# Windowed attention in a six-layer stack: the mix computed already turned, similarities on row halves, probabilities divided before the mix

**Trace summary.** The page is one execution under the profiler, slowest core; times in us unless marked ns, Lnnn a source line. Parts: engine busy times, 40 slices in busy tenths (PEclk is TensorE's granted clock), DMA queues, the critical chain, the costliest instruction groups (busy, mean ns, idle before and its releaser), DMA issues. The chain is left out here.

```text
span 2085.4 us, 52503 instructions
## 1 busy us (share of the span) xinstructions
PE 1863.5 (89%) x20373; PEld 1362.1 (65%) x20373; DVE 1667.8 (80%) x2496; ACT 1373.8 (66%) x2231; POOL 1209.2 (58%) x996
## 2 busy tenths in 40 slices
PE   4176679999999999998999999999999999999994
PEld 2144446777776767776777776777766777677774
DVE  7986578888887888887888887888887888888874
ACT  3033457777776777776777776777776777777763
POOL 2214376666666666665566664666666666666641
PEclk7588999999999999999999999999999999999997
DMA  0002022222222222222223222223222222222220
GB/s 26 11 0 84 1 57 65 65 59 76 72 69 65 62 59 76 64 71 72 52 60 84 72 61 59 59 62 87 72 52 68 60 79 72 63 72 53 60 60 21
DMA packets 95123, 124.23 MB, mean 60 GB/s; under 512 B 27916, under 2 KB 42192, under 8 KB 94928
## 3 DMA queue, kind: packets, MB, share of 16 engines
q1 hardware_dynamic: 94928, 121.55, 23.0%
HBM read 20.03 MB, written 1.05 MB: 10 GB/s over the span
## 5 line engine op out<-in xcount | busy, mean ns | idle before, releaser
L1427 POOL TENSOR_TENSOR local_roped<-local_roped,local_turned 128x1024 f32<-128x1024 f32 x192 | 454.1, 2365 | 166.0 <-DVE local_roped L1484 150.9
L1420 POOL TENSOR_TENSOR local_turned<-local_normed,local_tables 128x512 f32<-128x512 f32 x384 | 500.4, 1324 | 0.1
L1418 POOL TENSOR_TENSOR local_hold_p<-all_zero 128x1 f32<-128x1 f32 x192 | 117.5, 612 | 470.0 <-DVE local_normed L1478 464.4
L1107 PE MATMUL psum<-front_wqkv,local_xs_t 128*128 128x512 f32 x768 | 370.3, 605 | 1.5 <-DVE local_probs L1526 0.8
L1472 DVE TENSOR_REDUCE local_sums<-local_squares 128x16 f32<-128x1024 f32 x192 | 233.3, 1215 | 167.3 <-ACT local_squares L1313 167.3
L1351 ACT COPY front_k_t<-psum 64x1024 f32<-64x1024 f32 x192 | 193.1, 1006 | 102.7 <-PE psum L1120 101.6
L1484 DVE TENSOR_TENSOR local_roped<-local_normed,local_tables 128x1024 f32<-128x1024 f32 x192 | 238.5, 1242 | 12.4 <-DVE local_normed L1478 4.2
L1116 PE MATMUL psum<-front_wqkv,local_xs_t 128*128 128x512 f32 x384 | 201.0, 605 | 52.3 <-DVE local_hid_t L1489 42.8
L1478 DVE TENSOR_TENSOR local_normed<-psum,local_rnorm 128x1024 f32<-128x1024 f32 x192 | 231.0, 1203 | 9.5 <-ACT local_rnorm L1320 9.5
L1388 ACT COPY local_q_t<-psum 128x1024 f32<-128x1024 f32 x96 | 97.2, 1013 | 208.9 <-PE psum L1120 208.9
L1313 ACT ACTIVATE local_squares<-psum 128x1024 f32<-128x1024 f32 x192 | 196.4, 1023 | 56.7 <-PE psum L1107 54.4
(11 more groups left out here) (207 smaller groups left out, 3224.4 us busy)
## 6 DMA issues: line engine op xcount, KB each, us to landing
front_v_span<-local_v_rows SPq DMA_DIRECT2D x576, 128.0 KB, 2.4
front_v_span<-local_v_rows SPq DMA_DIRECT2D x380, 64.0 KB, 2.0
front_wqkv<-in_L_ffn_Wqkv SPq DMA_DIRECT2D x18, 512.0 KB, 3.6
front_wo<-in_L_ffn_Wo SPq DMA_DIRECT2D x6, 512.0 KB, 4.8
front_w<-in_L_ffn_W SPq DMA_DIRECT2D x6, 341.0 KB
rwkv_xin<-in_L_attn_x SPq DMA_DIRECT2D x2, 512.0 KB, 4.1
all_rotary<-in_rotary SPq DMA_DIRECT2D x1, 1024.0 KB, 6.3
out<-final_y SPq DMA_DIRECT2D x2, 512.0 KB, 3.2
```

The costliest lines, as they stand in the source:

```text
L1107: mm = pe.matmul(dst[:, c:c + 512], xs_t[:, t.s, 0:P], wqkv[:, part * INNER + c:part * INNER + c + 512], start=True, stop=True)
L1420: pool.tensor_tensor(heads(turned[:])[:, :, half:half + HALF], heads(normed[:, which, t.s, :])[:, :, HALF - half:HEAD_DIM - half], tab[:, ...
L1427: pool.tensor_tensor(roped[:, which, t.s, :], roped[:, which, t.s, :], turned[:], ALU.add).then_inc(roped_done, 1)
```

**Starting point.**

- time, median of 3: 2081.84 us (2081.66 to 2084.26)
- the profiled execution: 2087.21 us, span 2085.4 us
- PE busy: 1863.5 us, 89% of the span
- PEld (weight loads) busy: 1362.1 us, 65%
- DVE busy: 1667.8 us, 80%
- ACT busy: 1373.8 us, 66%
- POOL busy: 1209.2 us, 58%
- granted TensorE clock, mean: 0.961 of full speed

**Reference program.**

```python
def attn_layer(x, Wqkv, qs, ksc, Wo):
    q, k, v = heads of x @ Wqkv
    q, k = rotary(l2norm(q) * qs), rotary(l2norm(k) * ksc)
    out = local_attention(q, k, v)
    return out @ Wo

def local_attention(q, k, v):          # bq: windows of 32; bk2, bv2: 64 keys and values each
    sim = jnp.einsum('bhwie,bhwje->bhwij', bq, bk2) * QK_SCALE
    sim = jnp.where(mask, -jnp.finfo(sim.dtype).max, sim)
    attn = jax.nn.softmax(sim, -1)
    out = jnp.einsum('bhwij,bhwje->bhwie', attn, bv2)
```

**Change tried.** The mix makes its output with the head's elements on the partitions: the block-diagonal values (128 columns) are stationary and 32 columns of turned probabilities are streamed. The result is what the projection out takes, so the transposes of the mixed tile go, and ScalarE copies the product from PSUM to the projection's input. The division by the sum is done on the probabilities in SBUF, before they are turned. The similarities take each head by itself, 64 rows and 64 key columns, two heads in the two row halves of the array; the key tile has no zeros any more, and one copy of 128 partitions fills it instead of two of 64. The values' tile has its two heads beside each other. q_t, probs_t and o_t have two buffers. The order of the step changes on all engines but SyncE.

```diff
-        self.k_t = st.sbuf("k_t", [P, 2, PAIRS, 2, WINDOW + P])
-        self.v_span = st.sbuf("v_span", [P, 2, WINDOWS, 2, PAIRS * HEAD_DIM])
+        self.k_t = st.sbuf("k_t", [P, 2, PAIRS, WINDOW + P])
+        self.v_span = st.sbuf("v_span", [P, 2, WINDOWS, PAIRS, 2, HEAD_DIM])
...
+                halves = slice(0, P // 2), slice(P // 2, P)
+
+                def head(t, c, e):
+
+                    return t[:, e * 512 + c * HEAD_DIM:e * 512 + (c + 1) * HEAD_DIM]
...
-                            mm = pe.matmul(sim_ps[rows, c * 2 * SPAN:(c + 1) * 2 * SPAN], q_t[:, c, rows],
-                                           k_t[:, t.s, c, :, w * WINDOW:w * WINDOW + SPAN],
-                                           start=False, stop=(c == PAIRS - 1), skip_group_check=True)
+                            for e, half in enumerate(halves):
+                                mm = pe.matmul(head(sim_ps, c, e)[rows], q_t[half, t.s, c, rows],
+                                               k_t[half, t.s, c, w * WINDOW:w * WINDOW + SPAN],
+                                               start=False, stop=(c == PAIRS - 1), skip_group_check=True)
...
-                def mix(t, pairs):
-
-                    for c in pairs:
+                def claim(dst, column, start):
+
+                    pe.matmul(dst[:, 0:1], consts.ident_b[:], column, start=start, stop=start, skip_group_check=True)
+
+                def mix(t, chunks):
+
+                    for c in chunks:
                         for w in range(WINDOWS):
                             rows = slice(w * WINDOW, (w + 1) * WINDOW)
-                            mm = pe.matmul(kv_ps[rows, c * P:(c + 1) * P], probs_t[:, c, rows],
-                                           v_span[:, t.s, w, :, c * HEAD_DIM:(c + 1) * HEAD_DIM], start=True, stop=True)
+                            mm = pe.matmul(kv_ps[:, c * P + w * WINDOW:c * P + (w + 1) * WINDOW],
+                                           v_span[:, t.s, w, c].rearrange("p e d -> p (e d)"), probs_t[:, t.s, c, rows], start=True, stop=True)
                     mm.then_inc(mix_psum, 1)
-
-                def turn_mixed():
-                    for c in range(PAIRS):
-                        mm = pe.transpose(turn_ps[:, c * P:(c + 1) * P], mixed[:, c * P:(c + 1) * P], consts.ident[:])
-                    mm.then_inc(ot_psum, 1)
...
-                        for e in range(2):
-                            rows = slice(e * HEAD_DIM, (e + 1) * HEAD_DIM)
-                            mm = act.copy(k_t[rows, p1.s, :, e, WINDOW:], turn_ps[rows].rearrange("p (c k) -> p c k", c=PAIRS))
-                        mm.then_inc(kt_ready, 1)
+                        act.copy(k_t[:, p1.s, :, WINDOW:], turn_ps.rearrange("p (c k) -> p c k", c=PAIRS)).then_inc(kt_ready, 1)
...
+                    if t:
+                        act.wait_ge(mix_psum, 2 * t.N + 2)
+                        act.copy(o_t[:, t.s], kv_ps.rearrange("p (c k) -> p c k", c=PAIRS)).then_inc(ot_ready, 1)
...
+                    if t:
+                        dve.wait_ge(total_inv, t.N + 1)
+                        dve.tensor_tensor(heads(probs[:, t.s, :]), heads(probs[:, t.s, :]), by_head(total[:, t.s, :]),
+                                          ALU.mult).then_inc(probs_normed, 1)
...
-                        dve.tensor_tensor(heads(mixed[:]), heads(kv_ps), by_head(total[:, t.s, :]), ALU.mult).then_inc(mixed_done, 1)
```

More of the change, by code:

```diff
@@ L934, in local_stage @@
         turned = st.sbuf("turned", [P, INNER])
-        q_t = st.sbuf("q_t", [P, PAIRS, P])
+        q_t = st.sbuf("q_t", [P, 2, PAIRS, P])
         v_rows = st.sbuf("v_rows", [P, 2, 2, PAIRS * HEAD_DIM])
@@ L939, in local_stage @@
         total = st.sbuf("total", [P, 2, HEADS])
-        probs_t = st.sbuf("probs_t", [P, PAIRS, P])
-        mixed = st.sbuf("mixed", [P, INNER])
-        o_t = st.sbuf("o_t", [P, PAIRS, P])
+        probs_t = st.sbuf("probs_t", [P, 2, PAIRS, P])
+        zero_b = st.sbuf("zero_b", [P, 1], BF16)
+        o_t = st.sbuf("o_t", [P, 2, PAIRS, P])
         stats = st.sbuf("stats", [P, 2, 2, 6])
@@ L956, in local_stage @@
          qt_psum, qt_ready, kt_psum, kt_hist, kt_ready, v_psum, v_ready, v_moved0, v_moved1, v_kept0, v_kept1, sim_psum, top_done, sim_sub, exp_done,
-         total_done, total_inv, pt_psum, pt_ready, mix_psum, mixed_done, ot_psum, ot_ready, wo_psum, wo_added) = st.sems(
+         total_done, total_inv, pt_psum, pt_ready, mix_psum, probs_normed, ot_ready, wo_psum, wo_added) = st.sems(
             "tables_done "
@@ L961, in local_stage @@
             "qt_psum qt_ready kt_psum kt_hist kt_ready v_psum v_ready v_moved0 v_moved1 v_kept0 v_kept1 sim_psum top_done sim_sub exp_done "
-            "total_done total_inv pt_psum pt_ready mix_psum mixed_done ot_psum ot_ready wo_psum wo_added")
+            "total_done total_inv pt_psum pt_ready mix_psum probs_normed ot_ready wo_psum wo_added")
         (shift_psum, stats_done, aggr_done, var_done, rstd_done, xn_done, xnt_psum, xnt_ready, up_psum,
@@ L974, in local_stage @@
         by_head = lambda t: t.rearrange("p (h o) -> p h o", o=1).to_broadcast([P, HEADS, HEAD_DIM])
+        halved = lambda t: t.rearrange("p (e c d) -> p e c d", e=2, d=HEAD_DIM)
+        by_parity = lambda t: t.rearrange("p (c e d) -> p e c d", e=2, d=HEAD_DIM)
+        by_pair = lambda t: t.rearrange("p (c d) -> p c d", c=PAIRS)
         K, Q = 0, 1
@@ L1039, in keep_values @@
                     for e in range(2):
-                        sp.dma_start(v_span[e * SPAN:e * SPAN + WINDOW, t.s, 0, e, :],
-                                     v_rows[P - WINDOW:P, t.s, e, :]).then_inc(v_kept[t.s], 16)
+                        sp.dma_start(v_span[e * SPAN:e * SPAN + WINDOW, t.s, 0, :, e, :],
+                                     by_pair(v_rows[P - WINDOW:P, t.s, e, :])).then_inc(v_kept[t.s], 16)
                 def move_values(t):
@@ L1048, in move_values @@
                             n = WINDOW if w == 0 else SPAN
-                            sp.dma_start(v_span[(e + 1) * SPAN - n:(e + 1) * SPAN, t.s, w, e, :],
-                                         v_rows[(w + 1) * WINDOW - n:(w + 1) * WINDOW, t.s, e, :]).then_inc(v_moved[t.s], 16)
+                            sp.dma_start(v_span[(e + 1) * SPAN - n:(e + 1) * SPAN, t.s, w, :, e, :],
+                                         by_pair(v_rows[(w + 1) * WINDOW - n:(w + 1) * WINDOW, t.s, e, :])).then_inc(v_moved[t.s], 16)
                 def both(t):
@@ L1161, in project_out @@
                     for c in range(PAIRS):
-                        mm = pe.matmul(small_ps[:, 0:DIM], o_t[:, c, :], wo[:, c, :], start=(c == 0), stop=(c == PAIRS - 1))
+                        mm = pe.matmul(small_ps[:, 0:DIM], o_t[:, t.s, c, :], wo[:, c, :], start=(c == 0), stop=(c == PAIRS - 1))
                     mm.then_inc(wo_psum, 1)
@@ L1175, in step @@
                             pe.wait_ge(qt_ready, p1.N + 1)
[L1176 to L1179, removed]
+                        elif m1:
+                            pe.wait_ge(pt_ready, m1.N + 1)
                         up((0, 1), up_psum)
+                    if p2:
+                        if m1:
+                            pe.wait_ge(ot_ready, m1.N + 1)
+                        elif p1:
+                            pe.wait_ge(k_normed, p1.N + 1)
+                        project(p2, 1, kv_ps, wk_loaded, k_psum)
+                    if m2:
+                        if pair(m4):
+                            pe.wait_ge(xn_done, 4 * m4.M + 4)
+                        elif p2:
+                            pe.wait_ge(xst_ready, p2.N + 1)
+                        elif pair(m5):
+                            pe.wait_ge(ffn_added, TILES + m5.M)
+                        pe.wait_ge(ot_ready, m2.N + 1)
+                        project_out(m2)
                     if p1:
@@ L1201, in step @@
                         turn_qk(p1, K, kt_psum)
[L1202 to L1208, removed]
                         pe.wait_ge(v_ready, 2 * p1.N + 1)
                         values(p1, 1)
-                    if m1:
-                        pe.wait_ge(mixed_done, m1.N + 1)
+                        if p2:
+                            pe.wait_ge(q_normed, p2.N + 1)
+                        elif t:
+                            pe.wait_ge(sim_sub, t.N + 1)
+                        onto_mask(p1)
+                    if t:
                         if p1:
@@ L1216, in step @@
                             pe.wait_ge(hid_done, 3 * m6.M + 3)
[L1217 to L1225, removed]
+                        pe.wait_ge(probs_normed, t.N + 1)
+                        turn_probs(t)
                     if pair(m4):
@@ L1234, in step @@
                         mm.then_inc(xnt_psum, 1)
[L1235 to L1258, removed]
                     if pair(m6):
                         pe.wait_ge(hid_done, 3 * m6.M + 3)
-                        if p3:
-                            pe.wait_ge(xst_ready, p3.N + 1)
-                        elif m2:
```

(136 more changed lines are left out.)

19 lines of the change are left out of this document (removed).

**Effect.** Change in run time: +41.4%.

The kernel takes 2944.66 us after the change (median of 4, 2932.48 to 2960.21) against 2083.05 us before: a ratio of 1.414, interval 1.4071 to 1.4208. The change costs 862 us, 9.0 us in each of the 96 steps.

The account below looks back on a forecast made before the run. PE was taken to bound the local stage; per step +4.9 (mix) - 1.0 (transposes) + 1.0 (similarities) = 4.9 us, 470 us over 96 steps, about 2530, a little less for filled idle time: 2500 us, range 2120 to 2680.

Parts of the forecast that it names:

- TensorE's matmuls (PE) set the pace: Local stage: PE is busy nearly all the time, other engines have room, so a step costs PE's instructions, about 18.2 us.
- The new mix at full clock: Mix: 64 loads of 128 columns need 6.9 us a step, not hidden by 32-column streams, against 2.0 before: +4.9 us.
- The step that failed: All blocks of a step: loads and spacings priced at rates from the trace before, with no term for the clock.
- The similarities: the term: Similarities, 64 to 128 instructions: 4.1 us instead of 2.0 if loads serialize, no more if halves run parallel; taken +1.0 us.
- The transposes taken away: Mixed tile: its eight transposes go, saving 1.02 us a step at the spacing of the roped tile's transposes.
- The strongest way to the other side: Whole-array loads overlap to 32 ns, row halves run parallel: mix stays, similarities halve, -2 us a step, 1890 us; faster 0.16.

**Why the prediction was wrong.**

The forecast was slower, which held, at 2500 us with a range of 2120 to 2680; measured were 2944.66 us.

The main cause of the loss is the shape of the mix's products. Before, 64 instructions a step each loaded 32 columns and streamed 128, four side by side; now each loads the full 128 columns of values and streams 32. With the old shape put back and all the rest of the change kept, the kernel took 2022.04 us in place of 2944.66, though that version leaves out the turning of the mixed tile, which the old shape needs (some 86 us by estimate: 96 steps of 0.9). The 923 us between the two shapes have two parts of about the same size:

- the products at full clock. With the same loads of 128 columns but 128 streamed columns the clock stayed at 1.00 and the kernel took 2467.39 us, 445 us above the old shape. The products start 111 to 113 ns apart, where they started 32 ns apart before;
- the clock. From those 2467.39 us to 2944.66 are 477 us. In the new mix the granted clock falls to 0.50 (1.2 GHz) while PE has no gap, and in the step shown it comes back only some 5.6 us after the mix has ended.

Point by point:

- **That TensorE's matmuls (PE) set the pace and the other engines have room: right.** PE is busy for 198.92 of 200 us after the change, VectorE for 118.57.
- **The new mix at full clock: the size was right, a little larger than forecast.** Forecast were 108 ns for each load of 128 columns, which a stream of 32 columns can't hide, and 6.9 us a step. At full clock the instructions lie 111 to 113 ns apart whether 32, 64 or 128 columns are streamed, 7.2 us a step where the mix took 2.0, so +5.2 us and not +4.9. That streaming isn't the bound is shown; whether it is the number of loaded columns, or that four products no longer lie side by side in the array, isn't (before, 31.7 ns apart in four column groups, each group took one every 127 ns). The Trainium skill, page "TensorE: Matmul & The Clock Gate", section "LDWEIGHTS (loading the stationary operand)", puts a load at its number of columns divided by 1.2, in ns, whatever the rows; an estimate of 107 ns for 128 columns. The trace agrees at full clock, with a spacing of 111 ns; at half clock the spacing is 213.
- **The step that failed: every load and every block was priced at the full clock.** The sum took the rates of a trace whose clock was 1.00, carried them into a mix that streams a quarter as much per instruction, and put what the clock would do at nothing, without a reason. In the kernel after the clock averages 0.79 between 300 and 2900 us. The mix costs 10.8 us a step and not 6.9, and blocks that nobody changed went up with it: projections of queries and keys from 370.3 to 429.5 us, the transposes of the roped tiles from 208.3 to 276.8. That term is 477 us (the run with the same loads and 128 streamed columns against the kernel after), and it was missing altogether; at full clock the kernel's 2467.39 us lie inside the forecast's range. The Trainium skill, page "TensorE: Matmul & The Clock Gate", section "Part 1: The HAM clock gate", says that a hardware block sets the clock by how busy the PE has been. Here PE's rows show no gap in the mix when the clock falls, and with the same loads and 128 streamed columns it averaged 1.00; so a timeline of PE without a gap is no sign that the clock will hold.
- **The similarities: the term had the wrong sign.** Forecast was +1.0 us a step, halfway between no change and a doubling, because the 31.7 ns between instructions was held to be a possible floor of the load. Measured: 64 instructions start in 0.79 us, 12 ns apart, and the 128 of a step take 1.6 us where the 64 of before took 2.0. The weight loads last 105 ns each, so some eight are under way at once, where the old block, with loads of 109 ns that start 32 ns apart, had three or four. That is how two row halves running side by side would look; that products of half the rows and half the streamed columns are cheaper by themselves was not tried.
- **The transposes taken away: right, a little too large.** Forecast were 1.02 us a step, the spacing of another block of eight transposes. The block that went took 0.88 us from its start to the next block.
- **Together:** the forecast's own terms, 4.9 us a step and 470 us in all, give 2552 us on top of 2082 and not the 2530 that it states. With the terms as measured and the clock at full speed the sum is 5.2 - 0.9 - 0.4 = 3.9 us a step, 2083 + 96 x 3.9 = 2457 us; the run with the clock at full speed took 2467. The rest is the clock. The wrong sign of the similarities moved the forecast some 135 us towards the measured time, which was luck: without it the forecast would have missed by more.
- **The strongest way to the other side, 1890 us: refuted where it mattered.** It supposed that products on the two row halves run in parallel and that loads of the whole array overlap down to the 32 ns of before. The first part came true in part (1.6 us a step and not 1.0); the products with full loads stay at 111 ns at full clock.

**What to carry to other kernels.**

Count the columns that TensorE loads, and the products that lie side by side, as well as the columns it streams: turning a product round so that the wide operand becomes stationary saved eight transposes a step (0.9 us) and paid 5.2 us in the mix, with the clock still at full speed. Then look at what the clock will do: a long row of products with wide loads and few streamed columns looks busy without a gap and can still bring the clock to half, and the blocks behind it pay too. When busy times of untouched groups rise between two traces, read the granted clock before looking for contention.

**What the runs showed of the hardware that was not expected.**

- The granted clock falls to 0.50 in the middle of 64 gapless products that each load 128 columns of fp32 and stream 32; in the same program with 64 streamed columns the average from 600 to 1800 us is 0.98, with 128 it is 1.00. More streaming for the same loads made the kernel 477 us faster.
- fp32 products of 64 rows, 32 stationary and 64 streamed columns in alternating row halves start 12 ns apart (64 in 0.79 us); products of 128 rows, 32 stationary and 128 streamed columns start 31.6 ns apart (32 in 1.01 us); products that load 128 columns over the whole array start 111 to 113 ns apart, whether they stream 32, 64 or 128.
- A saving on the busiest engine arrived in part only: 37 us less of similarities gave 13.5 us, and 98 us less of PE gave 59. Part of the rest is time that PE waits for VectorE (20.6 us before the mix in the first case, where it was 9.2).
